# One stage for the last attention, the routing and the experts

**Profiler page.** One profiled execution on the slowest core, in us unless ns is written; L12 is line 12 of the kernel. 1 busy time (PEld: TensorE's weight loads), 2 busy tenths in 40 slices (PEclk: granted clock), 3 DMA queues, 4 the chain that ended last, 5 costly groups with the idle time before them and its releaser, 6 DMA issues. The chain is left out here.

```text
span 1217.2 us, 32616 instructions
## 1 busy us (share of the span) xinstructions
PE 1140.7 (94%) x12615; PEld 880.3 (72%) x12616; DVE 706.1 (58%) x1815; ACT 462.7 (38%) x1347; POOL 279.5 (23%) x360
## 2 busy tenths in 40 slices
PE   7997999999999989999978999999998997889997
PEld 5775888788788678887966777777666885446664
DVE  6896645545545555554248888888785885212222
ACT  2452534435334121211035565565553662022221
POOL 1700000000000000000243554554523540422222
PEclk9898999999999989999679999999999998799999
DMA  8621000000000085000101121111144552122221
GB/s 261 187 62 25 1 1 0 0 0 0 0 0 1 1 228 136 0 0 1 36 10 41 43 53 43 35 52 48 33 127 128 143 138 81 53 51 46 36 40 14
DMA packets 69948, 65.54 MB, mean 54 GB/s; under 512 B 32768, under 2 KB 60832, under 8 KB 69372
## 3 DMA queue, kind: packets, MB, share of 16 engines
q1 hardware_dynamic: 61916, 45.32, 14.9%
q0 software_dynamic: 7968, 19.32, 5.5%
HBM read 52.34 MB, written 13.19 MB: 54 GB/s over the span
## 5 line engine op out<-in xcount | busy, mean ns | idle before, releaser
L1660 ACT ACTIVATE xattn_exps<-xattn_ps_s,xattn_top 128x256 f32<-128x256 f32 x256 | 118.0, 475 | 78.0 <-DVE xattn_top L1728 78.0
L741 PEld LDWEIGHTS attn_ps_q<-attn_xnT,w_b_q 128*128 128x128 f32 x1024 | 118.8, 193 | 12.6 <-issue 12.6
L741 PE MATMUL attn_ps_q<-attn_xnT,w_b_q 128*128 128x128 f32 x1024 | 123.4, 276 | 0.0
L1227 POOL TENSOR_TENSOR fold_last_cos<-raw_last,all_consts 64x64 f32<-64x64 f32 x1 | 0.3, 314 | 525.2 <-POOLq L1039 525.2
L795 PE MATMUL attn_ps_out<-w_b_o,attn_oT 128*128 128x256 f32 x480 | 106.5, 380 | 1.8 <-DVE all_x L976 1.5
L795 PEld LDWEIGHTS attn_ps_out<-w_b_o,attn_oT 128*128 128x128 f32 x480 | 90.0, 190 | 15.1 <-DVE all_x L976 2.4
L849 ACT COPY attn_qT<-attn_ps_q 128x512 f32<-128x512 f32 x64 | 38.0, 594 | 148.2 <-PE attn_ps_q L741 148.2
L1735 DVE STREAM_TRANSPOSE xattn_expsT<-xattn_exps 128x1024 f32<-128x1024 f32 x64 | 79.4, 1241 | 21.4 <-ACT xattn_exps L1660 21.4
L1725 DVE TENSOR_REDUCE xattn_raw_top<-xattn_ps_s 128x4 f32<-128x1024 f32 x64 | 77.8, 1216 | 14.2 <-PE xattn_ps_s L1552 14.1
L1552 PE MATMUL xattn_ps_s<-xattn_kT,xattn_qT 64*32 64x256 f32 x2048 | 69.5, 381 | 2.9 <-ACT xattn_exps L1660 2.9
L1562 PE MATMUL xattn_ps_o<-xattn_expsT,xattn_kv 32*64 32x256 f32 x2048 | 63.6, 380 | 4.6 <-DVE xattn_last_scores L1771 3.9
(11 more groups left out here) (329 smaller groups left out, 2338.9 us busy)
## 6 DMA issues: line engine op xcount, KB each, us to landing
xattn_inverse<-xattn_inverse_rows SPq DMA_DIRECT2D x30, 256.0 KB, 4.1
all_c<-in_ctx SPq DMA_DIRECT2D x64, 64.0 KB, 1.9
moe_gate<-in_f_gate SPq DMA_DIRECT2D x8, 512.0 KB, 8.4
moe_up<-in_f_up POOLq DMA_DIRECT2D x8, 512.0 KB, 4.6
moe_down<-in_f_down POOLq DMA_DIRECT2D x8, 512.0 KB, 4.9
sorted_x<-all_zeros SPq DMA_DIRECT2D x1, 2944.0 KB, 16.3
experts_x_in<-sorted_x SPq DMA_DIRECT2D x23, 128.0 KB, 2.3
xattn_v_stage<-xattn_v_rows SPq DMA_DIRECT2D x16, 136.0 KB, 1.9
```

Source lines behind the costliest of these rows:

```text
L741: last = nc.tensor.matmul(ps_q[g % 2][:, h * P:(h + 1) * P], wq[:, c, head * DH:(head + 1) * DH], xnT[u][:, c, :], start=(c == 0), stop=(c ...
L1660: nc.scalar.activation(exps[g % 2][:, nkeys * k:nkeys * (k + 1)], ps_s[g % 2][:, nkeys * k:nkeys * (k + 1)], ACT.Exp, bias=top[u][:, n:n + ...
```

**Old kernel.**

| what | before |
|---|---|
| median of 3 runs | 1223.96 us (1221.45 to 1233.77) |
| the profiled execution's own time | 1219.28 us |
| span of the profile | 1217.2 us |
| TensorE busy | 1140.7 us (94%) |
| VectorE busy | 706.1 us (58%) |
| ScalarE busy | 462.7 us (38%) |
| GpSimd busy | 279.5 us (23%) |

**Task.**

```python
    x = x + _L0_xattn_ref(_layernorm(x, axis=-1), ctx_512, L0_xattn_Wq, L0_xattn_Wkv_expand, L0_xattn_Wout)
    x = x + _L0_attn_ref(_layernorm(x, axis=-1), L0_attn_g_norm, L0_attn_Wq, L0_attn_Wkv, L0_attn_Wout, L0_attn_g_out)
    x = x + _L0_ffn_ref(_layernorm(x, axis=-1), L0_ffn_Wr, L0_ffn_br, L0_ffn_W1, L0_ffn_W2)
    x = x + _L1_xattn_ref(_layernorm(x, axis=-1), ctx_512, L1_xattn_Wq, L1_xattn_w_kc_q, L1_xattn_w_kc_kv, L1_xattn_W_qr, L1_xattn_W_kr, L1_xattn_Wo)
    x = x + _L1_attn_ref(_layernorm(x, axis=-1), L1_attn_Wq, L1_attn_bq, L1_attn_Wk, L1_attn_bk, L1_attn_Wv, L1_attn_bv)
    x = x + _L1_ffn_ref(_layernorm(x, axis=-1), L1_ffn_router_w, L1_ffn_gate_w, L1_ffn_up_w, L1_ffn_down_w)
```

```python
        route = jax.nn.sigmoid(x @ router_w)
        max_ind = jnp.argmax(route, axis=1)
        max_prob = jnp.take_along_axis(route, max_ind[:, None], axis=1)
        for e in range(num_experts):
            mask = (max_ind == e)[:, None]
            h = jax.nn.silu(x @ gate_w[e]) * (x @ up_w[e])
            out = out + jnp.where(mask, h @ down_w[e], 0.0)
        out = out * max_prob
```

**Modification.**

`route_tokens` and `expert_ffn` go, and the last attention becomes `attention_and_experts`, one block that holds all three. Within it:

- The rows of tiles 0 to 7 are normalised by GpSimd during attention, with roots that GpSimd works out; those of tiles 8 to 13 by ScalarE, also with roots of GpSimd; the last two by VectorE. Six tiles are turned and routed in attention's last two steps, the other ten behind them.
- The normalised rows, with each token's probability as a 257th column, go to memory in token order by three transfers. There is no sorted table any more, and none has to be filled with zeros first.
- Ranks come from one accumulation of bf16 products. From each token's place in the sorted order two one-hot tables are made, one of its row in a slot and one of its slot; 16 bf16 products of them give, for each slot and row, the token.
- GpSimd gathers each slot's 128 rows from memory by these tokens, one indirect transfer for each slot, two slots ahead.

In three earlier stages the roots at the end are for 14 tiles and made a step or more earlier (in the first one on GpSimd), and the next stage works out those of the last two tiles; a few products that nobody reads are added at seams.

```diff
+ALL_BUT_TWO, LAST_TWO = range(0, TILES - 2), range(TILES - 2, TILES)
...
+    def pool_roots(self, pool, semaphore, eps, scale, tiles):
+        link = Link(pool, semaphore, self.POOL_LINKS)
+        link.tile(0)
+        g, root = self.nc.gpsimd, Root(self.nc, self.work, TILES, tiles)
+        link(g.tensor_scalar(root.v, self.moments[:, tiles.start:tiles.stop, 1], scale, self.consts[:, C_LN + eps:C_LN + eps + 1],
+                             ALU.mult, ALU.add))
+        link(g.tensor_scalar(root.y0.bitcast(I32), root.v.bitcast(I32), -0.5, float(Root.MAGIC), ALU.mult, ALU.add))
+        for y, out in ((root.y0, root.y1), (root.y1, root.y2), (root.y2, root.y3)):
+            link(g.tensor_tensor(root.b, y, root.v, ALU.mult))
+            link(g.tensor_tensor(root.a, root.b, y, ALU.mult))
+            link(g.tensor_scalar(root.b, root.a, -0.5, 1.5, ALU.mult, ALU.add))
+            link(g.tensor_tensor(out, y, root.b, ALU.mult))
+        link.end()
...
-            sp.wait_ge(zeros_made, 3)
-            rows = sorted_x.rearrange("(j p) n -> p j n", p=P)
-            sp.dma_start(rows[:, :, 0:DIM], zeros[:, :].unsqueeze(1).to_broadcast([P, SLOTS, DIM])).then_inc(zero_filled, 16)
...
-            for t in range(TILES):
-                nc.gpsimd.indirect_dma_start(sorted_x, bass.IndirectOffsetOnAxis(position[:, t:t + 1], 0), rows_all[:, t, :], None)\
-                  .then_inc(s["scattered"], 16)
-            pool.wait_ge(s["scattered"], 16 * TILES)
...
-            keep_busy(32)
...
+                if t - POOL_LEAD == 10:
+                    pool.wait_ge(s["early_stats"], 1)
+                    pool.wait_ge(s["xn_ready"], len(EARLY))
+                    moments.pool_roots(pool, s["early_roots"], EPS_LN, 1.0, EARLY)
+                if t - POOL_LEAD in (11, 12, 13):
+                    for e in range(3 * (t - POOL_LEAD - 11), min(3 * (t - POOL_LEAD - 10), len(EARLY))):
+                        early_row(e)
+            pool.wait_ge(s["middle_stats"], 1)
+            pool.wait_ge(s["xn_ready"], TILES)
+            moments.pool_roots(pool, s["middle_roots"], EPS_LN, 1.0, MIDDLE)
...
+            def gather(j):
+                g.indirect_dma_start(x_in[j % 2][:, :], None, normed, bass.IndirectOffsetOnAxis(token[:, j:j + 1], 0),
+                                     bounds_check=TOKENS - 1, oob_is_err=False).then_inc(s[f"x_got{j % 2}"], 16)
+
+            pool.wait_ge(s["x_in_clear"], 2)
+            pool.wait_ge(s["normed_stored"], 16 * 3)
+            pool.wait_ge(s["token_ready"], 1)
+            gather(0)
+            gather(1)
+            pool.wait_ge(s["out_stored"], 32)
+            for j in range(SLOTS + 2):
+                if j + 2 < SLOTS:
+                    pool.wait_ge(s["x_turned"], j + 1)
+                    pool.wait_ge(s["prob_kept"], j + 1)
+                    gather(j + 2)
+                if j >= 2:
+                    pool.wait_ge(s["y_ready"], j - 1)
+                    g.indirect_dma_start(out, bass.IndirectOffsetOnAxis(token[:, j - 2:j - 1], 0), y_out[j % 2][:, :], None,
+                                         bounds_check=TOKENS - 1, oob_is_err=False, compute_op=ALU.add)\
+                     .then_inc(s[f"y_stored{j % 2}"], 16)
...
+            run_steps(pe, step, -2, TILES, 2, TILES - 3)
+            for t in range(6, TILES + 1):
                 if t < TILES:
+                    turn_row(t)
+                route(t - 1)
+            pe.wait_ge(s["scores_out"], TILES)
+            keep_busy(3, ps_g[0])
+
+            pe.wait_ge(s["own_ready"], 1)
+            pe.wait_ge(s["tables16"], 3)
+            own = own16[:, :, :].rearrange("p t e -> p (t e)")
+            mm(ps_rank, before16[:, :], own, start=True, stop=False, skip_group_check=True)
             for t in range(TILES):
+                after = TILES - t
+                last = mm(ps_rank[:, (t + 1) * EXPERTS:], ones16[:, :], own16[:, t:t + 1, :].to_broadcast([P, after, EXPERTS]),
+                          start=False, stop=True, skip_group_check=True)
+            last.then_inc(s["ranked"], 1)
+            keep_busy(6, ps_g[0])
+
+            pe.wait_ge(s["rows_hot"], 1)
             for t in range(TILES):
+                last = mm(ps_token, row_hot[:, t, :], token_hot[:, t, :, :].rearrange("p a j -> p (a j)"),
+                          start=(t == 0), stop=(t == TILES - 1))
+            last.then_inc(s["token_made"], 1)
+            keep_busy(4, ps_g[0])
...
+            link(v.tensor_copy(split[:, :, :], split_int[:, :, :]))
+            dve.wait_ge(s["tables_ready"], 3)
+            of_slot = [P, TILES, SLOTS]
+            link(v.tensor_tensor(slot_hot[:, :, :], split[:, 1, :].unsqueeze(2).to_broadcast(of_slot),
+                                 consts[:, C_SLOT:C_SLOT + SLOTS].unsqueeze(1).to_broadcast(of_slot), ALU.is_equal))
+            v.tensor_tensor(token_hot[:, :, 0, :], slot_hot[:, :, :], of_tile[:, :].unsqueeze(2).to_broadcast(of_slot), ALU.mult)
+            v.tensor_scalar(token_hot[:, :, 1, :], slot_hot[:, :, :], of_p[:, 0:1], None, ALU.mult)
+            of_rows = [P, TILES, P]
+            v.tensor_tensor(row_hot[:, :, :], split[:, 0, :].unsqueeze(2).to_broadcast(of_rows),
+                            of_row[:, :].unsqueeze(1).to_broadcast(of_rows), ALU.is_equal).then_inc(s["rows_hot"], 1)
```

More of the change, by code:

```diff
@@ L125, in roots, with aggregate @@
         root(link)
+        link.end()
+    POOL_LINKS = 14
+    def aggregate(self, tiles):
+        for t in tiles:
+            last = self.nc.vector.bn_aggr(self.moments[:, t, :], self.stats[:, t, :])
+        return last
+    def pool_roots(self, pool, semaphore, eps, scale, tiles):
[10 more added lines that the diff above has]
+            link(g.tensor_tensor(out, y, root.b, ALU.mult))
         link.end()
@@ L411, in step @@
                         queries(i + 1, 1 - u)
[L412 removed]
+                late = isinstance(i, int) and i == TILES
+                if cross and live(-2) and not late:
                     finish(i - 2, i if live(-1) else TILES)
@@ L1836, in route_tokens @@
     sb, pb, sem = scope(name)
+    vd = HD + 1
+    fc = INNER // P
     flat = TILES * EXPERTS
+    per_spare = TILES // 3 + 1
+    xn = sb("xn", [P, DIM])
     xnT = [sb(f"xnT{u}", [P, KC, P]) for u in range(2)]
[L1839 to L1842, removed]
@@ new lines, in attention_and_experts, with rows, spare_of, wait_rows @@
+    s = {n: sem(n) for n in names}
+    def rows(t, first=0, last=DIM):
+        buffer = spare[t // per_spare][:, 0:per_spare * ROW].rearrange("p (t n) -> p t n", n=ROW)
+        return buffer[:, t % per_spare, first:last]
+    def spare_of(n):
+        tiles = range(n * per_spare, min((n + 1) * per_spare, TILES))
+        return tiles, spare[n][:, 0:len(tiles) * ROW].rearrange("p (t n) -> p t n", n=ROW)
+    def wait_rows(engine, t):
+        if t in EARLY:
+            engine.wait_ge(s["early_rows"], t + 1)
+        elif t in MIDDLE:
+            engine.wait_ge(s["middle_rows"], t - MIDDLE.start + 1)
+        else:
+            engine.wait_ge(s["final_rows"], t - FINAL.start + 1)
@@ new lines, in _ @@
+            out_tiles = out.rearrange("(t p) n -> p t n", p=P)
+            for first, last in ((0, 12), (12, TILES)):
+                sp.wait_ge(s["x_ready"], last)
+                sp.dma_start(out_tiles[:, first:last, :], x_sb[:, first:last, :]).then_inc(s["out_stored"], 16)
+            normed_tiles = normed.rearrange("(t p) n -> p t n", p=P)
+            for n in range(3):
+                tiles, buffer = spare_of(n)
+                wait_rows(sp, tiles[-1])
+                if n == 1:
+                    wait_rows(sp, EARLY[-1])
+                if n == 2:
+                    wait_rows(sp, MIDDLE[-1])
+                sp.wait_ge(s["prob_ready"], n + 2)
+                sp.dma_start(normed_tiles[:, tiles.start:tiles.stop, :], buffer).then_inc(s["normed_stored"], 16)
@@ L1862, in _, with keep_busy @@
         @block.tensor
         def _(pe):
+            mm = nc.tensor.matmul
+            def keep_busy(products, bank):
+                for n in range(products):
+                    mm(bank, ident, consts[:, 0:512], start=True, stop=True)
+            keep_busy(1, ps_o[:, :])
             for semaphore, n in loaded:
@@ new lines, in keys_values @@
+            def keys_values(t, u):
+                pe.wait_ge(s["xnT_ready"], t + 1)
+                wait_count(pe, s["v_ready"], t)
+                for m in range(KC):
+                    for c in range(KC):
+                        mm(ps_k[m], w["k"][:, c, m * P:(m + 1) * P], xnT[u][:, c, :], start=(c == 0), stop=(c == KC - 1))
+                for c in range(KC):
+                    last = mm(ps_v, xnT[u][:, c, :], w["v"][:, c, :], start=(c == 0), stop=(c == KC - 1))
+                last.then_inc(s["kv_made"], 1)
@@ L2079, in _, with turned_out, keys_out @@
         def _(act):
-            def step(j, u, live):
+            nc.scalar.activation(tried[:, :], ident[:, 0:1], ACT.Exp)
+            def turned_out(t, u):
```

(70 more changed lines are left out.)

599 lines of the change are left out of this document (380 added, 219 removed).

**Effect.** Run time went down by 2.8%.

| | before | after |
|---|---|---|
| median | 1224.85 us (4 runs, 1221.45 to 1233.77) | 1195.97 us (4 runs, 1183.92 to 1197.16) |
| ratio, 95% interval | | 0.9724 (0.9677 to 0.9772) |
| profiled execution's own time | 1219.28 us | 1197.16 us |
| span of its profile | 1217.2 us | 1195.4 us |

The kernel became faster by 2.8% (2.3% to 3.2%). The two profiled executions are only 21.8 us of span apart, less than the medians' 28.9 us: the kernel before was caught in an execution quicker than its four timed ones, the changed one in the slowest of its four. Where the time went is therefore read stage by stage in the traces, and what a part is worth is taken from timed runs where there is one.

What follows compares the result with a forecast made beforehand. A chain of single steps, not throughput, was taken to bound the changed part. Hand-over 31 plus seams 3 minus losses 3 gives 31, with the dropped barrier 32: from 1223.96 to 1192 us, 1179 to 1204 in 8 of 10 cases.

Steps and rivals of the forecast that it cites:

- hand-over: From attention's last weighting product to the experts' first transposes: 62.3 us would become about 31, a gain of 31.
- The step that was wrong there: Between decision and experts: sixteen scatters, their landing, barrier and reload cost 26.1 us; their replacement would take about 7.
- The routing behind attention: Last weighting product to the logits' exponentials: hiding 14 tiles' normalising and turning six would cut 25.9 to about 12 us.
- The decision: After the exponentials: loses doubling sums, gains one-hot tables and the split of positions; about 12 us instead of 10.3.
- The token products and the gather: Ahead of the experts: 16 bf16 products, three VectorE steps, one gather and its landing, about 7 us instead of 26.1.
- The earlier seams: Other stage seams: a chain of 14 or 15 tiles' roots leaves VectorE's last step, 3 us gained for all.
- Attention's loss: In the last attention: about 2 us lost because GpSimd gets another chain and eight rows.
- The experts: Last stage: TensorE-bound, 142.2 us stays; gather and store cost GpSimd about 3.1 of 5.8 us per slot; lower clock 1 us.
- The rival: GpSimd's chain stalls attention some 15 us, queued gathers cost each slot 1 us: 38 us back, 1230 us; slower 0.03.

**Why the prediction was right, and which of its steps were wrong.**

The forecast was 1192 us with a range of 1179 to 1204, and the kernel takes 1195.97. Its total for the hand-over came out within a microsecond (31.0 us where 31 was forecast); several other steps missed, in both directions, and that they nearly cancel is luck.

**The main cause.** The time came from the hand-over between the last attention and the experts, 62.3 us before and 31.0 after in the traces; no run timed it by itself. Its larger half is the stretch in which rows went to a sorted table and came back: 26.1 us from the finished routing to the experts' first transposes became 4.0 us, one gather. That stretch was held by two chains at once, the sixteen scatters and the 32 pairs of products that nobody reads, both of which ended just ahead of the barrier (a pair is one product of `keep_busy`, two records of the trace). With 4 of 16 scatters, the rows of 12 tiles left out, the kernel before took 1225.09 against 1223.7 us, no gain; with 4 scatters and 8 pairs of products it took 1209.45 against 1225.26 us, a gain of 14 us. The change takes both away in one go.

**The step that was wrong there.** The prediction put the 26.1 us down to scatters, landing, barrier and reload, and never priced the unread products beside them. They ended last, at 1072.43 us with the reload at 1072.70; the scatters would have held it until an estimated 1071.6 (the end of the last one's issue, 1069.20, and the 2.4 us from there to the reload in the run with 4 scatters and 8 pairs). The sum came out right only because the change cuts the products too. By the run with 4 scatters, a version that kept 32 pairs would have won nothing on that stretch by fewer scatters.

**The routing behind attention**, forecast to shrink from 25.9 to about 12 us, took 13.1. The prediction had 14 tiles' normalising hidden behind attention; eight are, while ScalarE normalises the other six within this stretch, from 1019.99 us on, and TensorE waits 2.0 us for the first of them. With all 16 tiles turned behind attention instead of ten the stretch took 19.7 us, though at a mean granted clock of 0.51 instead of 0.68, so up to half of the 12.8 us is the early turning's.

**The decision**, forecast at about 12 us, took 12.4 to the finished one-hot tables, of which 2.9 us are a wait of the ranks for three pairs of unread products at 1.2 GHz; taking these out shortened the stretch from the exponentials to the transposes from 17.9 to 16.7 us only, since the rows' landing in memory became the limit. **The token products and the gather**, forecast at 7, took 5.6, of which 4.0 are the gather; the two steps together were 17.9 us against 19.

**The earlier seams** were forecast at 3 us; alone they bring 10 us (1213.68 against 1223.7 us). The mechanism named, roots off VectorE's last step, is there: a wait of 5.47 us of TensorE for VectorE at the end of the first stage is gone, worth 4.4 us. What was missed is the clock. Ahead of the feed-forward layer TensorE had been busy for 0.47 of 5 us and the granted clock of the layer's first 14.4 us was 0.70; with two more pairs of unread products and the shorter chain of roots it was busy for 4.22 of 5 us and the clock 1.00, and the layer takes 142.4 us instead of 148. Which of the two edits keeps the clock up was not tried. The Trainium skill, TensorE: Matmul & The Clock Gate, What's actually happening, says that a hardware monitor sets the array's clock by how busy it has been recently; this seam agrees, while the stage that folds weights (below), busy for 92% of its time at a mean clock of 0.64, shows that the busy share of the records does not settle it alone.

**Attention's loss** was forecast at 2 us for GpSimd's extra work and measured at 11.4 between the two traces; four traces of the old attention have 86.7 to 94.0 us and three with the new one 95.0 to 98.1. The blame went to the wrong thing: the diff also issues two loads of expert weights in a step instead of one, and the prediction overlooked it. Three early steps of attention, while these loads run, take 8.1, 8.5 and 7.5 us instead of 4.8 to 5.0, and the transfer of the values lands after a median of 4.4 us there. With one load a step the kernel took 1182.21 us, 8.8 us less by the ratios, though the intervals touch; attention took 89.5 us and the transfer of the values 2.2. Of what remains, 1.5 us stand in the last two steps, where TensorE and ScalarE turn six tiles; the steps in between are as long as before, so no cost of GpSimd's added work shows. The Trainium skill, DMA: Bandwidth & Descriptors, Issuing engines are not separate DMA queues, says that transfers started by GpSimd and by SyncE run on the same 16 transfer engines and interleave; the 34 KB stagings of SyncE that land later when GpSimd issues more 512 KB loads agree.

**The experts** were forecast unchanged, with 1 us for a lower clock. In the profiled execution they take 1.7 us more (139.0 against 137.3), in a start at 1.2 GHz. That is the execution's and not the change's: three variants of the changed kernel, gathers and all, have 137.3 us, and with only the earlier seams changed the old experts took 139.0. The gathers cost TensorE nothing that shows.

**The end.** From the issue of the last adding store to the end of the span it is 5.0 us in the four traces with the old last stages and 8.3 in the four with the new one. Nothing in the records fills the extra 3.3 us. The prediction had no such term, and no run here tried its cause; it stays open.

**The balance.** The seams brought 7 us more than forecast; attention lost 5 to 9 us more and the end 3.3 us that no term covered. With these the forecast's 32 us become 27 to 31, and 28.9 were measured.

**The rival**, in which GpSimd stalls attention by some 15 us and gathers queue behind the adding stores, came true in half of its size and not in its mechanism: attention did lose time, through the transfers. Its other half did not occur.

**What to carry to other kernels.**

Where a stage ends at a barrier, list every chain that ends there, the filler products on TensorE too: each alone may look like the price of the stretch, and cutting one of two equal chains brings nothing. When work is merged into an earlier stage, look at what its transfers meet there: a prefetch that is issued twice as fast cost 5 to 9 us, because small transfers on the path go through the same engines. A few unread products are worth their place where TensorE would otherwise stand idle ahead of a long stage, and cost time where a short step has to wait behind them. Before a few microseconds between two traces are put down to an edit, look at the same stage in a trace where its code is the same.

**What the runs showed of the hardware that was not expected.**

The stage that folds weights, between the feed-forward layer and the second latent attention, runs more often at 1.2 than at 2.4 GHz though TensorE is busy almost throughout. Its window in the kernel before and in the changed one:

```profile
578.50:618.90 40.40, 37.05 (x225) 34.41 (x225) 10.73 (x40) 3.41 (x6) 7.67 (x18) 0.64 0.11 27
```

```profile
569.00:613.80 44.80, 41.41 (x225) 37.87 (x225) 10.73 (x40) 3.43 (x6) 7.73 (x18) 0.56 0.10 25
```

TensorE is busy for 92% of both, at a mean granted clock of 0.64 and 0.56, and with the code unchanged the stage lasts 36 to 44 us in the eight traces, from its first record to the next stage's. What decides this is open. That alone makes 8 us of difference between single executions, as much as some parts of this change are worth; in the two profiled ones it is 4.4 us, most of the 7.1 by which the 21.8 us between these two traces fall short of the 28.9 between the medians.
